# Query and gate stages in another order, and five batches of values and sums per head group in place of eight

### Which function is being tuned?

```python
B, T, E = 2, 2048, 1024; H, HKV, DH = 32, 8, 32
xn = layernorm(x)                                   # float32
q, k, v = xn @ Wq.T, xn @ Wk.T, xn @ Wv.T           # 32 query heads, 8 key/value heads of 32
q, k = rope(q), rope(k)
scores = q @ k.T / sqrt(DH), causal                 # 4 query heads share one key/value head
s = (softmax(scores) @ v) @ Wo.T
g = silu((xn @ (qw * sw).T) + bias)                 # qw: int32 in [-128, 128)
out = x + s * g
```

### Which lines change?

Five batches per head group stand at banks 6, 13, 20, 27 and 33 in place of eight at every fourth bank; the copies of `p_val` and `p_sum` by ACT, and one POOL subtraction, move with them. Within a batch, what belongs to the previous head group now comes first. The bias additions to `z` on POOL move from the start of attention to the ends of the first four head groups. Up to two pieces that would open a new head group at the end of a bank's share are put off to the next bank. In the query stage the first pieces come after query group 6 instead of 5, and DVE rotates a pair's second half before it places queries and takes pieces. The parts of the output weights come one gate unit earlier, and the last two placements of queries one unit later.

```diff
--- before.py
+++ after.py
@@ -68,7 +68,7 @@
 
 LAST_BANK = [-(-START[kt + 1] // TB) - 1 for kt in range(NT)]
 
-BATCH_BANKS = range(3, N_X, 4)
+BATCH_BANKS = (6, 13, 20, 27, 33)
 VALUES_BEHIND = BANKS
 SUMS_BEHIND = 8
 TAIL = 8
@@ -95,7 +95,8 @@
 
 def pieces_until(n):
 
-    return min(HKV * N_P, int(round(N_P * (1 + LEAD + (n + 1) / N_X))))
+    due = min(HKV * N_P, int(round(N_P * (1 + LEAD + (n + 1) / N_X))))
+    return due - due % N_P if due % N_P <= 2 else due
 
 
 def pieces_at(n):
@@ -149,9 +150,9 @@
 
 
 
-QUERY_PIECES = (0, 0, 0, 0, 0, 4, 6, 6)
-O_PARTS = ((), (), (0,), (1, 2), (3, 4), (5, 6), (7,), ())
-GATE_PIECES = (5, 5, 6, 6, 5, 3, 2, 2)
+QUERY_PIECES = (0, 0, 0, 0, 0, 0, 6, 8)
+O_PARTS = ((), (0,), (1, 2), (3, 4), (5, 6), (7,), (), ())
+GATE_PIECES = (5, 6, 6, 6, 5, 4, 2, 2)
 
 
 def pair_group(j, m):
@@ -649,23 +650,24 @@
                     for k in range(TT, KC):
                         chunk_maximum(M_O, k)
                     lay_exponents(M_O)
+                if u == 3:
+                    take(QUERY_PIECES[2 * u])
+                    place_queries(2)
+                    place_queries(3)
+                rotate(j, 1)
                 if u == 2:
                     scale(M_O)
                     place_queries(0)
                     place_queries(1)
                     dve.wait_ge(masks_set, 1)
-                take(QUERY_PIECES[2 * u])
                 if u == 3:
-                    place_queries(2)
-                    place_queries(3)
-                rotate(j, 1)
-                take(QUERY_PIECES[2 * u + 1])
+                    take(QUERY_PIECES[2 * u + 1])
             for u in range(GATES):
                 if u in (1, 2):
                     place_queries(u + 3)
-                if u in (4, 5):
-                    place_queries(u + 2)
                 take(GATE_PIECES[u])
+                if u in (5, 6):
+                    place_queries(u + 1)
             dve.wait_ge(unit_ready, READY[M_O])
             nc.vector.scalar_tensor_tensor(out=c["out_scale"][:, :], in0=inv[:, M_V:M_V + 1], scalar=1.0 / (X_UP * V_DOWN),
                                            in1=inv[:, M_O:M_O + 1], op0=ALU.mult, op1=ALU.mult).then_inc(scales_ready, 1)
@@ -887,7 +889,7 @@
                          split=lambda k: pe.wait_ge(wq_split, k + 1) if n == 0 else None)
                 if n == 0:
                     meet_exponents(M_G)
-                if n == 2:
+                if n == 4:
                     meet_exponents(M_O)
                 if QUERY_PIECES[n] and not scored[0]:
 
@@ -985,8 +987,8 @@
     STEPS = HKV * NT
 
     POOL_STEPS = STEPS - NT
-    VALUES_END, SUMS_END, INVERT, CTX, CTX_HIGH = 4, 9, 15, 21, 23
-    REST_TILE = 8
+    VALUES_END, SUMS_END, INVERT, CTX, CTX_HIGH = 6, 7, 15, 21, 23
+    REST_TILE = 6
     with ExitStack() as stack:
         sb = lambda name, shape, dt: stack.enter_context(nc.sbuf_tensor(name, shape, dt))
         ps = lambda name, shape, dt: stack.enter_context(nc.psum_tensor(name, shape, dt))
@@ -1078,9 +1080,6 @@
 
         @block.gpsimd
         def _(pool):
-            pool.wait_ge(bias_in, 16)
-            for t in range(TT):
-                nc.gpsimd.tensor_tensor(z[:, t, :], z[:, t, :], c["bias"][:, :], ALU.add).then_inc(c["biased"], 1)
             for s in range(STEPS):
                 if s < POOL_STEPS:
                     add(nc.gpsimd, s)
@@ -1088,6 +1087,10 @@
                     g = s // NT - 1
                     pool.wait_ge(ctx_high, g + 1)
                     nc.gpsimd.tensor_tensor(cx[:, 1, g, :], cx32[:, :], cx[:, 0, g, :], ALU.subtract).then_inc(ctx_rest, 1)
+                if s % NT == NT - 1 and s // NT < TT:
+                    t = s // NT
+                    pool.wait_ge(bias_in, 16)
+                    nc.gpsimd.tensor_tensor(z[:, t, :], z[:, t, :], c["bias"][:, :], ALU.add).then_inc(c["biased"], 1)
 
         @block.scalar
         def _(act):
@@ -1212,10 +1215,19 @@
                             pe.wait_ge(ctx_rest, EARLY_GROUPS)
                         for m, g, a_, b_ in early_at(n % N_X):
                             output_product(nc, c, p_max[m], m, g, a_, b_)
+                g = n // N_X
                 for s in values_at(n):
-                    values(s)
+                    if s < g * NT:
+                        values(s)
                 for run in runs_at(n):
-                    sums(run)
+                    if run < g * RUNS:
+                        sums(run)
+                for s in values_at(n):
+                    if g * NT <= s:
+                        values(s)
+                for run in runs_at(n):
+                    if g * RUNS <= run:
+                        sums(run)
 
 
 def output_product(nc, c, acc, n, g, a_, b_):
```

### What did one profiled run look like?

How to read it: one execution, slowest core, us unless ns; L and a number is a source line. 1 busy time by engine, 2 the same in 40 slices (tenths; PEclk the granted TensorE clock), 3 DMA queues, 4 the chain that set the end, 5 groups by cost and what they waited for, 6 DMA issues and landing times. The chain is left out here.

```text
span 530.3 us, 9291 instructions; the slowest of 8 cores (521.8 to 530.3 us)
## 1 busy us (share of the span) xinstructions
PE 476.3 (90%) x3701; PEld 238.4 (45%) x3701; DVE 329.8 (62%) x565; ACT 293.6 (55%) x418; POOL 279.5 (53%) x165
## 2 busy tenths in 40 slices
PE   1788999999884889877999999999999999899996
PEld 1565858664342334332353534435353443434442
DVE  4988693553735476654667677776867777036362
ACT  2475443446333314864677677767767677666500
POOL 1013425367677531769575967678596776700000
PEclk9999899988897899978899999999999999899989
DMA  8894555819534396010000010000000000010421
GB/s 243 307 334 128 189 161 177 258 56 281 159 99 111 99 252 205 12 40 1 2 2 23 2 23 3 2 22 3 23 2 18 6 3 22 2 24 2 159 99 59
DMA packets 23528, 47.90 MB, mean 90 GB/s; under 512 B 5534, under 2 KB 11806, under 8 KB 23226
## 3 DMA queue, kind: packets, MB, share of 16 engines
q1 hardware_dynamic: 23484, 47.30, 29.7%
HBM read 40.82 MB, written 6.41 MB: 89 GB/s over the span
## 5 line engine op out<-in xcount | busy, mean ns | idle before, releaser
L1119 ACT ACTIVATE prob<-p_sc,exp_scale 128x512 f32<-128x512 f32 x272 | 168.3, 689 | 83.3 <-PE p_sc L1173 46.7
L1055 POOL TENSOR_TENSOR prob<-prob 128x1920 f32<-128x1920 f32 (+7 forms) x56 | 154.6, 2761 | 56.4 <-ACT prob L1119 38.4
L949 DVE TENSOR_REDUCE mpart<-out_acc 128x1 f32<-128x512 f32 (+3 forms) x263 | 143.3, 603 | 63.6 <-PE out_acc L935 56.6
L1170 PE MATMUL p_sc<-qs,ks 98*128 98x512 f16 (+3 forms) x368 | 106.7, 333 | 4.1 <-PEq L185 3.2
L935 PE MATMUL out_acc<-ks,qs 96*128 96x512 f16 (+2 forms) x270 | 93.5, 361 | 5.7 <-DVE mpair L965 4.4
L1197 PE MATMUL p_val<-prob,vs 128*32 128x512 f32 (+15 forms) x1024 | 72.9, 403 | 0.0
L1170 PEld LDWEIGHTS p_sc<-qs,ks 98*128 98x128 f16 x368 | 33.6, 99 | 58.7 <-issue 25.7
L829 PE MATMUL acc<-wg,qs 128*128 128x256 f16 x384 | 47.7, 289 | 5.5 <-DVE wg L557 3.9
L1224 PE MATMUL out_acc<-w_out,qs 128*128 128x512 f16 x192 | 50.2, 400 | 2.5 <-POOL qs L1090 1.5
L829 PE MATMUL acc<-xown,w_out 128*128 128x512 f16 x192 | 47.0, 410 | 0.0
L829 PEld LDWEIGHTS acc<-wg,qs 128*128 128x128 f16 x384 | 39.5, 103 | 13.1 <-issue 4.3
(11 more groups left out here) (103 smaller groups left out, 572.5 us busy)
## 6 DMA issues: line engine op xcount, KB each, us to landing
z<-in_x SPq DMA_DIRECT2D x8, 512.0 KB, 10.6
w_out<-in_wq SPq DMA_DIRECT2D x8, 512.0 KB, 9.1
pairs<-pair SPq DMA_DIRECT2D x16, 256.0 KB
qs<-in_wo SPq DMA_DIRECT2D x8, 512.0 KB, 7.0
w_out<-in_wo SPq DMA_DIRECT2D x8, 512.0 KB, 11.1
ks<-pairs SPq DMA_DIRECT2D x12, 256.0 KB, 4.4
staged<-pairs SPq DMA_DIRECT2D x24, 128.0 KB, 3.3
cs<-in_tables SPq DMA_DIRECT2D x5, 512.0 KB, 6.3
```

The lines of the kernel that those rows point to most:

```text
L949: nc.vector.reduce_max(into, bank[:, 0:width], AX.X).then_inc(c["max_taken"], 1)
L1055: eng.tensor_tensor(total, total, prob[:, START[kt]:START[kt + 1]], ALU.add).then_inc(tile_added, 1)
L1119: nc.scalar.activation(prob[:, b * TB:(b + 1) * TB], p_sc[n % BANKS][:, :], ACT.Exp, scale=c["exp_scale"][:, 0:1]).then_inc(exp_done, 1)
L1170: ins = nc.tensor.matmul(out, ks[0:KS, g, kt * P:(kt + 1) * P], rows, start=True, stop=not diagonal)
```

### What were the times without the change?

| | |
|---|---|
| median of 3 runs | 527.4 us (527.16 to 527.72) |
| profiled execution: its own time | 532.07 us |
| profiled execution: span of the slowest core (core 1) | 530.3 us; all cores 521.8 to 530.3 us |
| busy, core 1 | PE 476.3 us (90%), DVE 329.8 us (62%), ACT 293.6 us (55%), POOL 279.5 us (53%) |
| values L1197 / sums L1186, PE busy | 72.9 us x1024 / 32.5 us x512 |

### Did it help?

Change in run time: +1.1%.

The changed kernel takes 534.05 us (531.7 to 534.71), the kernel before 527.56 us in the same comparison: a ratio of 1.0113, 95% interval 1.0083 to 1.0143. It is slower by some 6.5 us, where 513 us was forecast.

What follows compares the result with a forecast made beforehand. PE was taken to bound the kernel, with fillable holes in query and gate stages. Gains of 2 + 2.4 + 2 + 2.6 + 2 + 3.3 = 14.3 us gave 513 us, between 507 and 521.

Steps and rivals of the forecast that it cites:

- better order fills holes in the query stage: Query stage: PE idles 7.20 us ahead of the first piece, waiting for placed queries; query group 6 fills 2 us.
- the later stall on a placement and most of the wait at the start of attention: A 2.45 us PE stall on a placement and most of 3.21 us at attention's start go: about 2.4 and 2 us.
- POOL's bias additions cost 2.6 us, and the clock another 2 us: PE's 2.67 us wait for POOL adding the bias goes, about 2.6 us; shorter stalls perhaps return 2 us of clock.
- a batch costs 0.24 us of overhead: Attention: each batch costs PE 0.16 us overhead plus some 0.08 us on entry; 24 fewer save 5.8 us.
- five batches cost 2.5 us through POOL's late additions and ACT's copy: Attention: larger batches start POOL's additions later and mix two groups over ACT's copy; 2.5 us taken off.
- The strongest way to slower: POOL's additions from bank 20 and the mixed batch make every group wait 2.5 us, 20 us lost: 531 us; slower 0.05.

### Why was the prediction wrong?

The forecast was 513 us (507 to 521); the change made the kernel slower, 534.05 against 527.56 us. The main cause is that the larger batches move POOL's addition of tile 3 onto the DVE multiplication that normalises the previous head group. That multiplication then takes 1.7 to 3.3 us in place of 0.68 us, just when PE has filled its three buffers and DVE's maxima set the pace. With that multiplication replaced by an instruction with one SBUF input, in the same place, the changed kernel took 0.9882 of the time of the kernel before in place of 1.0113, which is 12 us.

- That better order fills holes in the query stage, worth 2 us: nothing of it is seen. The stage took 63.8 us before and 64.3 us after in the median of the cores, with 11.6 and 13.1 us of idle PE in it. The wait for placed queries was read on the core where it was longest (7.20 us; 3.2 to 6.3 us on the others), and after the change it is 5.5 us or more on every core, with a wait of 2.7 us behind it, since DVE's next rotation waits for a split, as forecast.
- That the later stall on a placement and most of the wait at the start of attention go, worth 4.4 us: about half of it. The stall of 2.45 us had stood on three of eight cores, and in a second trace with the old order of this stage, that of the kernel before with only its batches changed, it was on none. The wait at the start of attention fell to 1.04 us, from 2.5 to 3.6 us by core. On cores that held a granted clock of 1.00 the gate stage went from 38.3 to 36.3 us; in the median of all it went from 40.1 to 37.6 us.
- That POOL's bias additions cost 2.6 us, and the clock another 2 us: too small. With eight batches kept, the time from the first score to the second group's 1920-wide addition fell from 44.1 to 36.9 us on core 7, by 7.2 us. PE's wait for POOL had been 2.6 to 5.0 us by core, and the granted clock, 0.88 over this stretch before, is 1.00 after.
- These parts together, with the eight batches kept, gave 9.7 us (515 against 524.7 us) where 11 were summed. The total came near, but in part by luck: one term came to nothing, one to about half, and the last was too small.
- That a batch costs 0.24 us of overhead, so 24 fewer save 5.8 us: mis-sized. Summed over a group, eight batches hold PE for 11.71 us and five for 11.31 us: 0.13 us a batch, 3.2 us in all. The 0.24 us was an intercept of 0.16 us, worked out from two batches, plus 0.08 us assumed for the entry.
- That five batches cost 2.5 us through POOL's late additions and ACT's copy: this is the step that failed. The waits it named hardly exist in the changed kernel (core 7): 1.2 us once for POOL, 0.3 us once for ACT. It counted POOL's additions as something that PE waits for, and put at nothing what they do to DVE (the held multiplication, 1.5 us a group) and what the pace of DVE and ACT does over seven banks (0.65 us a group). The five batches alone, put into the kernel before, made it 2.02% slower (10.4 us), the period going from 31.26 to 33.39 us; in the changed kernel they cost some 16 us in all, from the ratios 1.0113 with five and 0.9815 with eight (two executions), where a gain of 3.3 us was forecast.

Of the 2.13 us a period, 1.5 us are the held multiplication. The replacement also wrote one column in place of 512, but a case with nothing replaced points the same way: in the kernel with eight batches and short maxima, one multiplication on one core started 0.11 us behind a POOL addition and took 3.60 us, and the group took 32.92 us where it took 30.1 us on the other cores.

The other 0.65 us stay when the multiplication is made free. Cutting the maxima short as well takes away PE's last waits for DVE, and still the five batches are 0.8 us slower than eight with short maxima; then PE waits for ACT (0.67 us a group) and POOL (0.52 us). What the helpers have in common, argued from the rows and not shown by a run of its own, is their pace: outside the batches PE needs 0.54 us a bank where the maxima are short (18.4 us for 34 banks), while DVE needs 0.61 us for a bank's share of whole maxima (20.8 us a group) and ACT 0.57 us for its exponential, by the distance between starts where nothing holds them. They catch up while PE is in a batch, and with three buffers they can be ahead by no more than that, so a stretch of seven banks brings PE down to their pace. The first head group, which has nothing to normalise, fits this for DVE: with whole maxima it takes 31.73 us with five batches and 31.24 us with eight, with short maxima 29.53 us with five and 29.77 us with eight. How much of the later groups' 0.65 us is DVE's wait for the inverted sums is open.

On top of it the granted clock fell behind the waits in two groups of each core, which took 34.7 to 36.3 us, some 2.7 us or more in all; without the held multiplication no group did so, nor with it once the maxima were short.

The strongest way to slower that was named, POOL's chain from bank 20, named the right additions and the wrong victim: they end in time for PE's sums in all groups but one, but stand in DVE's way. Its 531 us came near the 534 us measured by another mechanism than the one named.

### What carries over to other kernels?

When a batch of work on the bounding engine grows, look at each helper engine with few buffers: it idles through the longer batch and can't catch up if its time for a bank is over that of the bounding engine (here 0.61 us for DVE and 0.57 us for ACT against 0.54 us of PE). And when an instruction of POOL moves, look for what DVE does at that time with two SBUF inputs: here one of 0.68 us cost 1.5 us a group. A gap of POOL that a DVE instruction happens to use is part of the schedule, though no semaphore shows it. And before a wait is priced from one profiled execution, look at it on every core: the two that the forecast read for the query and gate stages, 7.20 and 2.45 us, stood on one core and on three.

### What did the runs show of the hardware?

- A DVE multiplication of two SBUF tiles (128x512, 0.68 us) took up to 3.60 us when it started behind a POOL addition of two SBUF tiles, and ended 0.55 us after that addition; a DVE maximum over one SBUF tile of the same size took 0.69 us under the same addition.
- Leaving the maxima of the same pieces at 128 columns in place of up to 512 made even the layout with eight batches 1.2 us a group faster, though the profile of the kernel before shows PE waiting for DVE for only 0.7 us a group. The shorter waits, too short to be listed, add up to 0.2 us a group. More of it hides in the printed durations: a score matmul of 512 columns is printed with 0.38 us where the next starts 0.22 us behind it, so a wait of up to 0.16 us leaves no gap.
